# Cross attention of a decoder layer: 32-row score tiles, side term and row maximum in one VectorE operation

**Trace summary.** How to read it: one execution, slowest core, us unless ns; L and a number is a source line. 1 busy time by engine, 2 the same in 40 slices (tenths; PEclk the granted TensorE clock), 3 DMA queues, 4 the chain that set the end, 5 groups by cost and what they waited for, 6 DMA issues and landing times.

```text
span 104.2 us, 2276 instructions; the slowest of 8 cores (102.2 to 104.2 us)
## 1 busy us (share of the span) xinstructions
PE 80.6 (77%) x796; PEld 60.3 (58%) x796; DVE 75.4 (72%) x245; ACT 59.0 (57%) x170; POOL 29.2 (28%) x63
## 2 busy tenths in 40 slices
PE   6955988999869998974299927737999998873940
PEld 6924536688758777733265717626887775461420
DVE  4454216896999999999679503986389779988781
ACT  4044468777622348999005797256778997451710
POOL 3230000000050000000036200917777675838310
PEclk9999999999995579999855899997599999998596
DMA  2597679496581000000000000000000000000001
GB/s 44 140 205 134 98 210 236 98 362 184 176 280 43 0 6 6 0 6 0 0 0 3 0 0 0 6 0 0 0 0 0 0 0 3 6 0 3 0 0 50
DMA packets 4691, 5.99 MB, mean 58 GB/s; under 512 B 1432, under 2 KB 3624, under 8 KB 4520
## 3 DMA queue, kind: packets, MB, share of 16 engines
q1 hardware_dynamic: 4680, 5.85, 22.0%
HBM read 5.57 MB, written 0.28 MB: 56 GB/s over the span
## 4 chain that ended last, share of the span: by engine, by line
DVE 40%; PE 31%; ACT 13%; issue 5%; POOL 4%; DMA 4%; SPq 2%; POOLq 0%; DVEq 0%; ACTq 0%
PE ps L347 8%; PE ps L517 4%; DVE yt L1033 4%; PE ps L367 4%; DVE pr_s L1024 4%; DMA lay_s<-in_lay 4%; PE ps L503 4%; DVE Qx L1157 3%; PE ps L531 3%; ACT pb L712 3%; DVE DG L930 3%; PE ps L561 2%; POOL pb L819 2%; DVE gh L937 2%; ACT feat L623 2%
## 5 line engine op out<-in xcount | busy, mean ns | idle before, releaser
L712 ACT ACTIVATE pb<-ps,mx 128x128 f32<-128x128 f32 x32 | 11.3, 373 | 3.2 <-DVE mx L1173 3.2
L347 PE MATMUL ps<-xT,wqk_s 128*128 128x256 f32 x32 | 10.3, 464 | 2.4 <-ACT xT L614 1.6
L503 PE MATMUL ps<-Kx,Qx 128*128 128x128 f32 x64 | 9.5, 298 | 2.9 <-ACT pb L712 2.0
L920 DVE SCALAR_TENSOR_TENSOR KQ<-feat 128x512 f32<-128x512 f32 x8 | 5.5, 691 | 7.4 <-ACT feat L623 7.4
L503 PEld LDWEIGHTS ps<-Kx,Qx 128*128 128x128 f32 x64 | 8.6, 209 | 3.7 <-issue 2.8
L623 ACT ACTIVATE feat<-ps 128x512 f32<-128x512 f32 x16 | 8.4, 590 | 3.7 <-PE ps L347 3.7
L367 PE MATMUL ps<-KQ 64*128 64x80 f32 x128 | 9.2, 293 | 1.5 <-DVE DG L930 1.5
L367 PEld LDWEIGHTS ps<-KQ 64*128 64x128 f32 x128 | 8.3, 201 | 3.1 <-issue 2.8
L347 PEld LDWEIGHTS ps<-xT,wqk_s 128*128 128x128 f32 x32 | 6.6, 224 | 5.4 <-ACT xT L614 1.9
L819 POOL TENSOR_TENSOR pb<-pb,rden 128x512 f32<-128x512 f32 x7 | 7.9, 1122 | 6.0 <-DVE rden L1178 5.8
L354 PE MATMUL ps<-ones 128*128 128x128 f32 x48 | 8.4, 339 | 1.0 <-DVE ones L906 1.0
(11 more groups left out here) (147 smaller groups left out, 177.0 us busy)
## 6 DMA issues: line engine op xcount, KB each, us to landing
ctx_s<-in_ctxT SPq DMA_DIRECT2D x1, 1024.0 KB, 5.5
fw_f<-in_fw SPq DMA_DIRECT2D x1, 768.0 KB, 9.0
wqk_s<-in_wqk SPq DMA_DIRECT2D x2, 256.0 KB, 4.3
wqk_s<-in_wqk SPq DMA_DIRECT2D x1, 512.0 KB, 9.2
wv_s<-in_wv SPq DMA_DIRECT2D x1, 512.0 KB, 11.8
wo_s<-in_wo SPq DMA_DIRECT2D x1, 512.0 KB, 5.0
tri_s<-in_tri SPq DMA_DIRECT2D x2, 128.0 KB, 9.6
xw_s<-in_xw SPq DMA_DIRECT2D x1, 256.0 KB, 5.7
```

Of the source, the lines that this page charges most:

```text
L347: mm = nc.tensor.matmul(p_qk[:, u % 2, TOK * a:TOK * a + TOK], wqk_s[:, u, a, :], xT[:, :], start=True, stop=True)
L503: mm = nc.tensor.matmul(p_s[:, u % 2, P * i:P * i + P], Qx[e][:, u % RING, i // 2].rearrange("p h b -> p (h b)"), Kx[e][:, t, :], start=Tr ...
L712: last = nc.scalar.activation(pb[:, u % 2, i, :], p_s[:, u % 2, P * i:P * i + P], ACT.Exp, bias=mx[:, u % 2, i:i + 1], scale=-1.0, accum_o ...
L920: nc.vector.scalar_tensor_tensor(out=KQ[:, u // PC, :, u % PC].rearrange("p b a t -> p b (a t)"), in0=ex[:, u % 2, :].rearrange("p (b n) - ...
```

**Old kernel.**

- median of 3 runs: 105.52 us (105.12 to 106.56)
- span of the profiled execution, slowest core: 104.2 us (cores 102.2 to 104.2)
- busy share: PE 77%, VectorE 72%, ScalarE 57%, GpSimd 28%
- chain that ended last, by engine: VectorE 40%, PE 31%, ScalarE 13%, issue 5%, GpSimd 4%, DMA 4%
- start to first query/key projection: 0 to 9.08 us
- last layer-norm output `x1n` to first score matmul: 58.43 to 66.55 us
- cross attention, first score matmul to last weighed value: 66.55 to 89.87 us
- the rest: 89.87 to 104.2 us

**Task.**

```python
def _L0_xattn_ref(x, kv, mask, attn_bias, WQ_w, WQ_b, WK_w, WK_b, WV_w, WV_b, WO_w, WO_b):
    B, S, E, H = (2, 256, 128, 16)
    DK = E // H                      # 8
    Q = (x @ WQ_w.T + WQ_b).reshape(b, sq, H, DK).transpose(0, 2, 1, 3)
    K = (kv @ WK_w.T + WK_b).reshape(b, sk, H, DK).transpose(0, 2, 1, 3)
    V = (kv @ WV_w.T + WV_b).reshape(b, sk, H, DK).transpose(0, 2, 1, 3)
    T = jnp.einsum('bhqd,bhkd->bhqk', Q, K) / math.sqrt(DK)
    T = T + attn_bias[:, None, :, :]
    m2 = jnp.einsum('bi,bj->bij', mask.astype(T.dtype), mask.astype(T.dtype))
    T = jnp.where(m2[:, None, :, :] == 0, jnp.asarray(-1000000000.0, T.dtype), T)
    A = jax.nn.softmax(T, axis=-1)
    out = jnp.einsum('bhqk,bhkd->bhqd', A, V)
    out = out.transpose(0, 2, 1, 3).reshape(b, sq, E)
    return out @ WO_w.T + WO_b

x = x + _L0_attn_ref(_layernorm(x), ...)     # fast-weight attention over axis 0, 16 heads of 64, output layer norm
x = x + _L0_xattn_ref(_layernorm(x), ctx_1024, mask_BxS2_ik0, fside_BxSxS2_0, ...)
x = x + _L0_ffn_ref(_layernorm(x), ...)      # gated, weights rounded to three values, rows to 8 bits
```

**Change tried.** The units are cut in another way. A unit is now four heads g of one tile's four entry pairs (8 units again): each score tile has 64 rows (4 heads x 16 positions) for each of two entries, from a contraction over 32 rows, the 4 heads' 8 features, in which the other heads are zero. The queries are placed for all units at once: the projection's weights `wq_s` are masked beforehand, four matmuls give the four placements, and two ScalarE and two VectorE operations for each tile bring them to `Qx`. The side term, replicated to 128 partitions (`side_r`), is added by VectorE in the operation that takes the row extremum. The values carry a column of ones, so that the product has the sum of the exponentials; the weighed values are divided and masked in one VectorE operation, and a matmul with a selector gathers and turns the heads. GpSimd has no part in the units; it builds the new constants, the masked weights and the weight scales. All keys and values of the context are copied before the fast-weight attention ends, 128 rows in one operation; the rounding of the feed-forward weights follows, with one clip in bf16. Two ScalarE operations that filled `Qx` at the start are gone. The diff, cut to its core:

```diff
+T2 = 2
+TP = T // T2
+GH = 4
+HG = H // GH
+CT = TP // TILES
+HH = H // 2
+UNITS = TILES * GH
+VW = GH * DK + 1
+Q_SCALE = -1.0 / float(np.sqrt(DK))
...
-    uses += [(("xk", 0), 0), (("xv", 0), 1), (("xk", 1), 5), (("xv", 1), 1), (("wmean",), 1), (("xk", 2), 0),
-             (("xv", 2), 1), (("xv", 3), 5), (("xk", 3), 2)]
+    uses += [((kind, n), 2 + 2 * (n % 2) + k) for n in range(4) for k, kind in enumerate(("xk", "xv"))]
+    uses += [(("wmean",), 0)]
...
-        Kx = [sb(f"Kx{e}", [P, T, NB]) for e in range(2)]
-        Qx = [sb(f"Qx{e}", [P, RING, UT, HH, B]) for e in range(2)]
-        Vx = sb("Vx", [P, T, D])
-        qraw = sb("qraw", [P, TOK])
-        mx = sb("mx", [P, 2, 4])
-        rs = sb("rs", [P, 2, 4])
-        rden = sb("rden", [P, 2, 4])
+        Kx = sb("Kx", [P, T, NB])
+        Qx = sb("Qx", [P, T, HG, B])
+        Vx = sb("Vx", [P, T, GH, VW])
+        sc = sb("sc", [P, 2, CT, NB])
...
-            sp.wait_ge(kx_zero, 2)
             sp.wait_ge(side_sent, 16 * NG)
-            for e in range(2):
-                lo = 64 * (1 - e)
-                sp.dma_start(Kx[e][lo:lo + B].rearrange("b t k -> b (t k)"),
-                             bass.AP(tensor=side_dram.tensor, offset=0, ap=[[T * NB, B], [1, T * NB]])).then_inc(side_in, 16)
+            for k in range(T2):
+                sp.dma_start(side_r[64 * k:64 * k + 64].rearrange("p i k -> p (i k)"),
+                             bass.AP(tensor=side_dram.tensor, offset=TP * NB * k,
+                                     ap=[[0, HG], [T * NB, B], [1, TP * NB]])).then_inc(side_in, 16)
...
-            context_keys(0)
-            context_values(0)
-            context_keys(1)
+            for n in range(2):
+                context_keys(n)
+                context_values(n)
+            pe.wait_ge(wsum_ready, 3)
+            produced(nc.tensor.matmul(take(("wmean",))[:, 0:3], ones[:, :], wsum[:, :], start=True, stop=True), ("wmean",))
+            for n in range(2, 4):
+                context_keys(n)
+                context_values(n)
...
+            pe.wait_ge(wq_ready, 2)
             for j in range(TILES):
                 pe.wait_ge(x1n_ready, j + 1)
-                nc.tensor.transpose(p_x1T, x1n[:, j, :], id_s[:, :]).then_inc(x1T_full, 1)
-                keep_warm(WARM)
+                nc.tensor.transpose(p_x1T[j], x1n[:, j, :], id_s[:, :]).then_inc(x1T_full, 1)
+                keep_warm(WARM, 0)
                 pe.wait_ge(x1T_ready, j + 1)
-                if j >= 1:
-                    pe.wait_ge(qraw_ready, j)
-                nc.tensor.matmul(p_xq, xw_s[:, 0, :], x1T[:, P * j:P * j + P],
-                                 start=True, stop=True).then_inc(xq_full, 1)
-            pe.wait_ge(side_in, 32)
-            pe.wait_ge(qc_ready, 2)
-            keep_warm(3 * WARM)
-            def scores(u):
-                pe.wait_ge(qx_dve, u + 2)
-                if u >= 1:
-                    pe.wait_ge(qx_pool, u)
-                if u % 2 == 0:
-                    drained(pe, ("xk", u // 2))
-                if u == 1:
-                    drained(pe, ("xv", 3))
-                if u >= 2:
-                    pe.wait_ge(p_ready, u - 1)
-                for i in range(4):
-                    t, e = UT * u + i // 2, i % 2
-                    mm = nc.tensor.matmul(p_s[:, u % 2, P * i:P * i + P],
-                                          Qx[e][:, u % RING, i // 2].rearrange("p h b -> p (h b)"), Kx[e][:, t, :],
-                                          start=True, stop=True)
+                for h in range(HG):
+                    mm = nc.tensor.matmul(p_q[j][h // 2][:, P * (h % 2):P * (h % 2) + P], wq_s[:, P * h:P * h + P],
+                                          x1T[:, P * j:P * j + P], start=True, stop=True)
+                    if h % 2 == 1:
+                        mm.then_inc(xq_full, 1)
+            keep_warm(3 * WARM, 0)
+            def scores(p):
+                u = 2 * p
+                if p == 0:
+                    pe.wait_ge(qx_act, TILES)
+                    pe.wait_ge(qx_dve, TILES)
+                if p >= 2:
+                    pe.wait_ge(s_ready, u - 2)
+                j = u // GH
+                for i in range(CT):
+                    for k in range(T2):
+                        for n in range(2):
+                            g, t = u % GH + n, CT * j + i + TP * k
+                            r = slice(32 * g, 32 * g + 32)
+                            mm = nc.tensor.matmul(p_s[(u + n) % 4][64 * k:64 * k + 64, NB * i:NB * i + NB],
+                                                  Qx[r, t].rearrange("p h b -> p (h b)"), Kx[r, t, :], start=True, stop=True)
                 mm.then_inc(s_full, 1)
             def turn_probs(u):
-                if u < UNITS - 1:
-                    pe.wait_ge(pn_pool, u + 1)
-                else:
-                    pe.wait_ge(pn_dve, 1)
+                pe.wait_ge(p_ready, u + 1)
                 if u >= 2:
                     pe.wait_ge(pt_ready, u - 1)
-                for i in range(4):
-                    mm = nc.tensor.transpose(p_pt[:, u % 2, P * i:P * i + P], pb[:, u % 2, i, :], id_s[:, :])
+                for i in range(CT):
+                    mm = nc.tensor.transpose(p_pt[u % 2][:, P * i:P * i + P], pb[:, u % 2, i, :], id_s[:, :])
                 mm.then_inc(pt_full, 1)
             def weigh_values(u):
                 pe.wait_ge(pt_ready, u + 1)
-                if u % 2 == 0:
-                    drained(pe, ("xv", u // 2))
                 if u == 0:
-                    drained(pe, ("xk", 3))
-                if u >= 2:
-                    pe.wait_ge(om_ready, u - 1)
-                for i in range(4):
-                    t, e = UT * u + i // 2, i % 2
-                    mm = nc.tensor.matmul(p_pv[u % 2][64 * e:64 * e + 64, i // 2].rearrange("p h b -> p (h b)"),
-                                          Vx[:, t, 64 * e:64 * e + 64], pt[:, u % 2, i, :], start=True, stop=True)
+                    pe.wait_ge(vx_ones, 1)
+                if u >= 1:
+                    pe.wait_ge(om_ready, u)
+                j, g = u // GH, u % GH
+                for i in range(CT):
+                    for k in range(T2):
+                        mm = nc.tensor.matmul(p_pv[64 * k:64 * k + 64, i, :], pt[:, u % 2, i, 64 * k:64 * k + 64],
+                                              Vx[:, CT * j + i + TP * k, g, :], start=True, stop=True)
                 mm.then_inc(pv_full, 1)
+            def gather_heads(u):
+                pe.wait_ge(om_ready, u + 1)
+                if u == 0:
+                    pe.wait_ge(rsel_ready, 1)
+                if u == GH:
+                    pe.wait_ge(o2T_ready, 1)
+                g = u % GH
+                for i in range(CT):
+                    mm = nc.tensor.matmul(p_oT[32 * g:32 * g + 32, 32 * i:32 * i + 32],
+                                          om[:, u % 2, i].rearrange("p h d -> p (h d)"),
+                                          rsel[:, :, :].rearrange("p k b -> p (k b)"), start=True, stop=True)
+                mm.then_inc(oT_full, 1)
...
-            for i in range(UNITS + 3):
-                if i < UNITS:
-                    scores(i)
-                if 3 <= i < UNITS - 1:
-                    weigh_values(i - 3)
-                if 2 <= i <= UNITS + 1:
-                    turn_probs(i - 2)
-                if i >= UNITS - 1:
-                    weigh_values(i - 3)
-                if i == UNITS - 1:
+            scores(0)
+            scores(1)
+            for u in range(UNITS):
+                turn_probs(u)
+                if u in (1, 3):
+                    scores(u // 2 + 2)
+                if u >= 1:
+                    weigh_values(u - 1)
+                if u >= 2:
+                    gather_heads(u - 2)
+                if u == GH + 2:
                     project_cross(0)
+            weigh_values(UNITS - 1)
+            gather_heads(UNITS - 2)
             turn_rows(0)
+            gather_heads(UNITS - 1)
             gate_up(0)
...
-            act.wait_ge(lay_in, 16)
-            for e in range(2):
-                r = slice(64 * (1 - e), 64 * (1 - e) + 64)
-                nc.scalar.activation(Qx[e][r].rearrange("p r k h b -> p (r k h) b"),
-                                     sel_c[r].unsqueeze(1).broadcast_to([64, RING * UT * HH, B]), ACT.Copy).then_inc(qc_ready, 1)
...
             def copy_keys(n):
                 filled(act, ("xk", n))
-                for e in range(2):
-                    r = slice(64 * e, 64 * e + 64)
-                    last = nc.scalar.activation(Kx[e][r, 4 * n:4 * n + 4, :].rearrange("p t k -> p (t k)"),
-                                                bank(("xk", n))[r], ACT.Identity, bias=xc_s[r, 1:2])
-                freed(last, ("xk", n))
+                freed(nc.scalar.activation(Kx[:, 4 * n:4 * n + 4, :].rearrange("p t k -> p (t k)"), bank(("xk", n)),
+                                           ACT.Identity, bias=xc_s[:, 1:2]), ("xk", n))
...
```

(196 more changed lines are left out.)

191 lines of the change are left out of this document (93 added, 98 removed).

**Forecast.** ScalarE's queue was taken to limit layer norm to scores, and full TensorE and VectorE the units. From 105.5 us, 1.2, 0.5, 4.0 and 1.3 were taken off for 98.5 us, range 95.0 to 102.5.

**Effect.** The edit cost 7.0% of the run time.

The changed kernel takes 113.41 us (median of 6 runs, 112.8 to 114.58) beside 106.16 us (105.12 to 106.74) for the kernel before on the same chip: 1.070 times as long, 95% interval 1.062 to 1.078. The forecast was 98.5 us. Some executions of either kernel are slower because one group of four cores shows a lower granted clock and a longer span than the other; the ratios with an interval leave those out, the medians and the profiled execution of the changed kernel (114.58 us) do not.

A forecast was written before the change was run, and what follows sets the result against it.

The forecast's parts named there:

- the sum: Whole kernel: 105.5 less 1.2 (start), 0.5 (mask work), 4.0 (layer norm to scores) and 1.3 (units) gives 98.5 us.
- The engines' work in a unit: Units: TensorE about 2.2 us, VectorE 2.2 us, ScalarE without accumulator reads; period hardly falls from 2.3 us.
- The way to a slower kernel: Units: fused operation costs twice the nearest row, narrow tiles don't overlap, 3.5 us a unit for 2.3; slower 0.04.
- The sum for that case: Slower case: eight units at 3.5 us instead of 2.3 give back 9 us, ending at about 107 us.
- The start: Before the layer norm: first projection about 1.2 us earlier without two ScalarE operations; VectorE's mask work shrinks some 0.5 us.
- the mechanism: Layer norm to scores: ScalarE's queue delays the x1T copy; with copies made before 56 us, scores come 4 us earlier.
- The end: Feed-forward end after the units: claimed to stay as it was, with no term in the sum.

**Why the prediction was wrong.**

**The main cause.** The forecast costed TensorE's work in the units at the clock of the kernel before (0.98 to 1.00) and took 22 us for the stretch from the first score matmul to the last weighed value, after 23.3 us before. It took 30.5 us, since the granted clock fell to 0.50 (1.2 GHz of 2.4) as the units began and stayed there to the end of them, on all eight cores, with TensorE 19.4 of 20 us busy. The four transposes of a unit took 1.11 us for 0.66, the values 1.07 for 0.66, the gather 0.64 for 0.44, and VectorE and ScalarE waited. With one full-array matmul on constants added behind the transposes and one behind the values of each unit, and ten where TensorE first stands still, the clock stayed at 1.00, the stretch took 24.9 us and the kernel 106.7 us for 113.4: 6.7 us off by adding work to the busiest engine. What was missed is a condition of every duration in the sum, that the clock stays; it was read from rows in which it did. Of the 8.5 us by which the stretch exceeded the forecast 5.6 us came back in this way. The 2.9 us that are left can't be divided: TensorE was busy for all but 1.3 of the 24.9 us, but that holds fifteen added matmuls of 0.2 to 0.4 us each, and no run held the clock through the units without added work in them.

**Why the clock was lost.** In the changed kernel TensorE stands still 2.1 and 0.5 us behind the first scores, because the next matmuls need a whole pass of VectorE and ScalarE, and the clock falls there. The kernel before stands still 1.5 to 2.0 us in the same place; three of its eight cores show a dip (0.67 from 70 to 75 us on the slowest) and are back at 0.98 to 1.00 in the next 5 us. The changed one does not come back: its units consist of 32-row score tiles, values of 33 columns, a gather of 32, and transposes. With only the first standstill filled by matmuls on constants (fillers) the clock fell some us later on all eight cores, and one of them got it back during the units (110.7 us). With three fillers behind the transposes and three behind the values of every unit it held on all eight cores if they used the full array (110.3 us, with 1.6 us of added work in each unit), and fell on seven of eight if the same number of fillers, with the same streamed columns, were 32-row, 64-column tiles (131.5 us), though TensorE was busy 24.0 of 24 us; on one core it fell with no standstill longer than 0.13 us ahead of it. So neither the standstills nor the busy time tell the two runs apart; the tile shape of the added matmuls does. The eighth core held the clock and ended 18 us or more ahead on the same program, 108.4 us for 126.2 to 128.7, and over six executions five of 48 cores ended as early (104.8 to 108.4 us). The two kinds of filler differ in rows and in columns at once, and transposes were not tested apart, so which of these matters, and why a few cores held, stays open. The Trainium skill, "TensorE: Matmul & The Clock Gate", Part 1, says that "the default state is throttled, and activity releases the throttle" and calls the two states idle and busy; the two levels agree with the trace, but busy in the sense of the profile's rows did not release it here: 0.50 at 24.0 of 24 us.

**The engines' work in a unit was about rightly read.** TensorE's own work was put at about 2.2 us a unit; at full clock, read from the run with six full-array fillers in every unit, it is 1.45 us of values, gather and transposes and about 0.5 us of scores (1.03 us from start to start for a pair of units).
**The way to a slower kernel** was named, with a chance of 0.04 for slower, but by other causes: a fused operation at twice the price and tiles that don't overlap, so that a unit takes 3.5 us instead of 2.3. Both were not it. The unit did get slower, to 3.1 us from values to values (72.60 to 94.21 us, seven steps) for 2.3 before (74.86 to 88.45 us, six steps), but at half clock. The sum for that case was also off: eight units at 1.2 us more are 9.6 us above the old stretch, and with the 5.7 us gained ahead of it that makes 109.4 us, not about 107.

**The start.** Without ScalarE's two fills of `Qx`, and without a fill of `Kx` of 1.76 us that VectorE did ahead of its first statistics and that the forecast did not count, the first projection came 1.9 us earlier (7.14 us for 9.08, where 1.2 were forecast) and VectorE's fifth feature operation 4.2 us earlier (14.45 us for 18.61). But VectorE then waited 3.9 us on the slowest core for a mask load of 32-byte rows that landed at 19.1 us; before, the slowest core reached that point at 19.2 us without waiting. The sum had 1.7 us gained up to the layer norm; its output came 0.9 us later there. On the five cores that waited at most 1.0 us it came at 53.8 to 55.7 us, where all cores before had it at 57.6 to 58.6 us. With the masks taken after the last features the kernel took 111.3 us for 113.4, and the scores began at 59.7 to 61.6 us on all eight cores.

**Between layer norm and scores** the mechanism was right, the size off: 4 us were forecast, 2.6 us came (8.1 to 5.5 us), as the first tile's query matmuls ran at half clock, 1.91 us instead of 1.12. That explains 0.8 us of the 1.4 missing; the rest was not traced.

**The end** was said to stay. It grew from 14.3 to 17.5 us on the slowest core: the second tile's projection and what follows ran in part at half clock, and the last gathers stand ahead of it. With the clock held by one full-array matmul behind transposes and values it was 15.4 us, so about 2 of the 3.2 us are the clock's.

With both losses repaired, one full-array matmul behind the transposes and one behind the values of each unit and the masks taken later, the kernel took 104.2 us for 105.8, a ratio of 0.982 (0.973 to 0.991). The forecast of 98.5 us was too low even for that: the added matmuls still cost time, the stretch of the units is 24.9 us and so no shorter than the 23.3 us before, and only the gain ahead of the scores is left.

**What to carry to other kernels.**

Before a stage's matmuls are cut into narrow tiles, read the granted clock of its rows and ask whether the durations in the sum were taken at a clock that the new stage will keep. TensorE nearly always busy at a clock of 0.50 was not short of work here: one full-array matmul on constants behind the transposes and one behind the values of each unit, with ten ahead of the units, were worth 6.7 us. When an engine is freed early, look at what it meets next: the wait that its lateness used to hide, here for a load, takes the gain back.

**What the runs showed of the hardware that was not expected.**

- The granted clock stayed at 0.50 for 24 us with TensorE busy for all of it (32-row tiles, 33 and 32 columns, transposes), and at 1.00 for 24 us, 23.87 of them busy, on another core with the same instructions.
